# Order of VectorE's work in the attention part: a group's queries and keys behind the posterior product of a later group

## The chip, the cores and the metric

The kernel runs on one core of a Trainium2 chip. The metric is the device time of one launch in microseconds (us), taken as the median of three runs. A lower time is better. The engines are called TensorE (PE in the profile), VectorE (DVE), ScalarE (ACT), GpSimd (POOL) and SyncE (SP, which only issues DMAs here).

## What is computed

One layer of three parts, with a residual around the second and the third. The first part aligns 32 pairs of token sequences of 128 (a soft alignment by dynamic programming) and gives the gradient of its score, a 128 x 128 matrix for each pair. The second part is attention over these matrices, and the third is a mixture of eight experts with two chosen for each token:

```
h = tok_ref(x, itok)                       # 32 x 128 x 128: soft alignment, gradient
h = h + attn_ref(layernorm(h))             # attention (below)
h = h + ffn_ref(layernorm(h))              # 8 experts, top 2
# attn_ref: 8 heads of 16; one scalar query and key per head and token
Q = einsum('bthd,hd->bht', xh, Wq);  K = einsum('bthd,hd->bht', xh, Wk)
A = -(Q[:, :, :, None] - K[:, :, None, :]) ** 2
P = softmax(A / 4);  O = P @ V;  result = O @ Wm + input
```

## The kernel before

The program is one block per engine, with waits on semaphores between the engines written by hand. Each engine executes its instructions in the order in which they stand. After the alignment comes attention. It handles the 32 matrices one per *step* (`n`), in 8 *groups* of 4 matrices (`q`). All engines walk through the same `STEPS_OF_ATTENTION` (from -18 to 72), and each engine's loop names the pieces of work of a step in a fixed order. `front(piece, n, at)` runs a piece for the group that the table `FRONT[at]` puts at step `n`, `back` does the same with the table `BACK`, `quad(piece, n, ahead)` runs a piece once per group when `n + ahead` is a multiple of 4, and `pair(piece, n, ahead)` runs it for matrix `n + ahead` in every step.

The pieces that matter here, with the engine and the line under which the profile shows them:

- *logs* (`log_posterior`, VectorE, L1460) and *product* (`posterior`, VectorE, L1468 and L1470): they make the input matrices of a group from the loaded rows of the alignment; ScalarE's exponential (L1030) is between them.
- *first moments* (L1474 to L1484) and *first norms* (`first_norms`, L1491 to L1508): layer norm of the group. GpSimd's `inputs_normed` (L1260) works from the scales that the first norms write.
- *queries and keys* (`queries_keys`, VectorE, L1516, L1518, L1520): three instructions, from a projection that TensorE left in PSUM and ScalarE's rounded copy of it (L1059). GpSimd's `keys_of_heads` (L1268) then spreads the keys over the heads into `kx`, and that is what the score matmuls read.
- *scores* (`distances`, TensorE, L758), *squares* (`square`, ScalarE, L1064), *minima* (`nearest`, VectorE, L1525) and *exponentials* (ScalarE, L1071) of one matrix. TensorE issues the scores of matrix n + 2 first in step n, and ScalarE begins the step with their square, so whatever stands behind these two on their engines waits with them.
- *transposes* (TensorE, L781), copied out of PSUM by ScalarE (L1077, L1079) and, for odd matrices, VectorE (`turned`, L1531); then *weighted sums* (TensorE, L787 and L791).
- once per group: *numerators* (ScalarE, L1084 and L1085), *denominators* (VectorE reciprocal, L1536), *spread* (TensorE, L801), *normalise* (VectorE, L1540), *merge* (TensorE, L809), *residual* (VectorE, L1546), and for the experts `choose_first` and `choose_second` (from L1563), `read_ranks` (L1586), `places` (from L1593) and `gate_weights`.

`FRONT['keys']` is (-5, 1, 5, 8, 12, 16, 20, 24): queries and keys of group 1 stand in step 1, of group 2 in step 5, and so on. The scores of group q's first matrix stand in step 4q - 2, so for groups 1 and 2 this is the step right behind that of their queries and keys, and for groups 3, 4 and 5 it is two steps later. After step 33 the expert tiles follow, and each engine's loop runs into them in the same order.

Of the kernel before, what the change touches and what calls it, by code (L numbers as in the profile page):

```python
# [5 lines left out]
def tower(nc, tok_x, tok_y, we_t, w_proj, b_proj, w_gap, b_gap, iota66, wqk_pl, wv_bd, w_m, w_g, w_up, v_up, w_down,  # L6
# [27 lines left out]
    with ctx:  # L34
# [364 lines left out]
        for i in range(BLKS):  # L399
# [3 lines left out]
            for e in range(ROWS + LAG):  # L403
# [4 lines left out]
                if of_x:  # L408
# [9 lines left out]
                     keys=(-5, 1, 5, 8, 12, 16, 20, 24))  # L418

        def front(piece, n, at):  # L420
            if n in FRONT[at]:
                piece(FRONT[at].index(n))

        def pair(piece, n, ahead):
            if 0 <= n + ahead < NB:
                piece(n + ahead)

        def quad(piece, n, ahead):
            if (n + ahead) % 4 == 0 and 0 <= n + ahead < NB:
                piece((n + ahead) // 4)  # L430
# [16 lines left out]
        def back(piece, n, at):  # L447
            if n in BACK[at]:
                piece(BACK[at].index(n))
# [862 lines left out]
        def _(dve):  # L1312
# [225 lines left out]
            def normalise(q):  # L1538
                dve.wait_ge(s_bc, q + 1)
                V_.tensor_tensor(ont[q % 2][:, T:5 * T], ont[q % 2][:, T:5 * T], ps[:, 1, :], ALU.mult).then_inc(s_on, 1)  # L1540
# [201 lines left out]
            def up_weights_of(k):  # L1742

                if k in (0, EARLY, MIDDLE):
                    dve.wait_ge(s_wu, 16 * CHUNKS)
                    dve.wait_ge(s_table, (0, EARLY, MIDDLE).index(k) + 1)
                e = dve.value_load(tili[0:1, 1, k:k + 1], min_val=0, max_val=NX - 1)
                need(dve, s_up, 2 * k - 2)
                V_.tensor_copy(wtile[k % 2][:, 1, :], vup[:, bass.ds(e, 1), :].rearrange("p e f -> p (e f)")).then_inc(s_wv, 1)  # L1749

            def dve_tile(k, c, w, tail=0):
                if tail < 1:
                    up_weights_of(k + 1)
                if tail < 2:
                    hidden(k, c)
                if tail < 2:
                    destination(k, c, w)

            for n in STEPS_OF_ATTENTION:
                k = n - START  # L1760
                if 0 <= k < UNROLLED:
                    dve_tile(k, k % 4, k % YR)
                if n == START + 1:
                    normalise(NQ - 1)
                pair(nearest, n, 2)
                back(read_ranks, n, 'read')
                front(queries_keys, n, 'keys')
                quad(residual, n, -7)
                back(second_moments, n, 'moments')
                front(log_posterior, n, 'logs')  # L1770
                pair(turned, n, 0)
                if n < START:
                    quad(normalise, n, -5)
                back(second_norms, n, 'norms')
                back(choose_first, n, 'first')
                back(choose_second, n, 'second')
                front(first_norms, n, 'norms')
                front(posterior, n, 'product')
                front(first_moments, n, 'moments')
                quad(denominators, n, -4)  # L1780
                back(places, n, 'read')
                back(gate_weights, n, 'weights')
                for at, part in ((0, table_constants), (TABLE_AT, early_counts), (TABLE_AT, early_tiles),
                                 (NB + 9, early_done), (NB + 10, middle_counts), (NB + 12, middle_tiles),
                                 (NB + 14, middle_done), (NB + 18, whole_tiles), (NB + 24, all_counts),
                                 (NB + 25, last_counts), (NB + 26, last_tiles), (NB + 27, last_rows)):
                    if n == at:
                        part()
                if n == START - 1:
                    up_weights_of(0)  # L1790
# [71 lines left out]
```

## Time and profile before

| what | value |
|---|---|
| median of 3 runs | 621.52 us (618.83 to 622.29) |
| span of the profiled execution | 642.8 us |
| VectorE busy | 448.4 us (70% of the span) |
| ScalarE busy | 394.3 us (61%) |
| TensorE matmuls busy | 373.1 us (58%) |
| GpSimd busy | 303.5 us (47%) |
| alignment | up to about 186 us from the span's start |
| attention | about 186 to 385 us |
| expert tiles | about 385 to 640 us |

The profiled execution is 21.3 us longer than the median run. All positions below are microseconds from the start of the profiled span. A row of the timeline gives start, duration, engine, line, operation, output and inputs, and in brackets how long the engine sat idle before it and which work ended that wait. A duration of an instruction overlaps by some 0.1 us with the start of the next on the same engine, so a chain on one engine is best read from start to start.

### The profile page before, as it was taken

Reading aid. Unit: us, or ns where it says so; the run is one execution under the profiler, and the core shown is the slowest. Engines: PE = TensorE matmul, PEld = TensorE weight load, DVE = VectorE, ACT = ScalarE, POOL = GpSimd, SP = SyncE. Lnnn points to the kernel's source line nnn. Section 1 sums busy time; section 2 is a strip of 40 time slices with the busy share of each in tenths; the row PEclk is TensorE's granted clock in tenths of the full one; section 3 lists DMA queues with packets and bytes.
Section 4 is the critical chain, followed back from the end, with each engine's and each line's share of the span. In section 5 each row is a group of like instructions: output and inputs, shape, how many; then the busy total and the mean of one; then the engine's idle time right before and its main releaser. Section 6 shows DMA issues by size and latency. Waiting matters only on the chain.

```text
span 642.8 us, 14076 instructions
## 1 busy us (share of the span) xinstructions
PE 373.1 (58%) x3595; PEld 326.1 (51%) x3595; DVE 448.4 (70%) x1539; ACT 394.3 (61%) x1176; POOL 303.5 (47%) x478
## 2 busy tenths in 40 slices
PE   3300000000004787877797767998888789999990
PEld 2200000000002565665566557887887789988990
DVE  4499999999957679899977745667656234343662
ACT  3266666665724888898888925556544446555650
POOL 1097979797923112132365440343454545444331
PEclk9999999999999988888888879899999989999996
DMA  5279855141664333352010010111222221214544
GB/s 113 48 143 179 150 109 106 21 87 35 150 153 130 101 116 116 113 150 73 18 35 27 30 47 14 34 48 43 52 59 64 72 58 56 59 53 117 150 131 114
DMA packets 113292, 54.26 MB, mean 84 GB/s; under 512 B 57102, under 2 KB 108942, under 8 KB 113061
## 3 DMA queue, kind: packets, MB, share of 16 engines
q1 hardware_dynamic: 103758, 43.49, 29.0%
q0 software_dynamic: 4320, 8.47, 4.0%
q10 hardware_dynamic: 5136, 1.41, 1.0%
q8 instruction: 31, 0.51, 0.3%
q14 instruction: 47, 0.38, 0.2%
HBM read 29.61 MB, written 24.19 MB: 84 GB/s over the span
## 4 chain that ended last, share of the span: by engine, by line
PE 34%; DVE 27%; issue 12%; ACT 10%; POOL 5%; DMA 5%; another core or an unknown queue 2%; SPq 1%; ACTq 1%; DVEq 1%; POOLq 0%
PE ps L859 18%; PE ps L869 7%; DVE D L1392 5%; POOL D L1213 3%; ACT sq L1071 3%; DVE D L1380 3%; DVE D L1402 2%; DVE ps L1371 2%; PE ps L781 2%; DMA D<-in_tok_x 2%; DVE mn L1525 2%; POOL D L1205 1%; PE ps L791 1%; PE ps L787 1%
## 5 line engine op out<-in xcount | busy, mean ns | idle before, releaser
L859 PE MATMUL ps<-xcol,wspace 128*128 128x128 f32 x1136 | 144.1, 281 | 20.5 <-ACT xcol L1103 15.9
L859 PEld LDWEIGHTS ps<-xcol,wspace 128*128 128x128 f32 x1136 | 134.7, 194 | 25.0 <-ACT xcol L1103 19.0
L1732 DVE TENSOR_TENSOR sq<-sq,ps 128x512 f32<-128x512 f32 x71 | 48.8, 687 | 86.9 <-PE ps L859 43.5
L1253 POOL DMA_INDIRECT xd_dram<-pay,slot x64 | 62.5, 977 | 94.2 <-ACT sq L1109 66.6
L1292 POOL DMA_INDIRECT y_dram<-ybuf,dest x71 | 69.9, 984 | 74.3 <-ACT ybuf L1117 49.5
L1213 POOL TENSOR_TENSOR D<-D 128x256 f32<-128x256 f32 x130 | 95.0, 733 | 0.0
L731 PE MATMUL ps<-zdiag,ones_f 32*128 32x32 f32 x2 | 0.6, 405 | 160.9 <-DVE zdiag L1448 160.9
L731 PEld LDWEIGHTS ps<-zdiag,ones_f 32*128 32x128 f32 x2 | 0.5, 304 | 161.2 <-DVE zdiag L1448 161.2
L1071 ACT ACTIVATE sq<-sq,mn 128x128 f32<-128x128 f32 x256 | 78.0, 393 | 0.0
L869 PE MATMUL ps<-wdn,sq 128*128 x568 | 77.0, 280 | 1.7 <-ACT ybuf L1117 1.6
L1109 ACT ACTIVATE sq<-ps 128x512 f32<-128x512 f32 x71 | 42.3, 596 | 52.6 <-PE ps L859 52.5
L869 PEld LDWEIGHTS ps<-wdn,sq 128*128 128x128 f32 x568 | 70.2, 195 | 2.5 <-issue 2.3
L977 ACT ACTIVATE D<-D 64x2 f32<-64x2 f32 (+1 forms) x154 | 31.1, 202 | 53.4 <-DVE D L1392 42.3
L1205 POOL TENSOR_TENSOR D<-D 128x64 f32<-128x64 f32 x130 | 39.9, 307 | 47.1 <-DVE D L1392 46.3
L781 PE MATMUL ps<-eye_sb,sq 128*128 128x128 f32 x256 | 42.9, 322 | 32.5 <-DVE pt L1531 19.2
L1402 DVE TENSOR_TENSOR_SCAN D<-ps,D 128x128 f32<-128x128 f32 x130 | 59.4, 457 | 1.1 <-DVE D L1380 0.3
L781 PEld LDWEIGHTS ps<-eye_sb,sq 128*128 128x128 f32 x256 | 34.6, 166 | 45.9 <-issue 37.3
L1117 ACT ACTIVATE ybuf<-ps,rowgate 128x128 f32<-128x128 f32 x71 | 26.0, 366 | 41.8 <-PE ps L869 33.4
L1392 DVE TENSOR_TENSOR_SCAN D<-ps,D 128x64 f32<-128x64 f32 x130 | 44.2, 340 | 8.4 <-DMA D<-th_dram 7.7
L1525 DVE TENSOR_REDUCE mn<-sq 128x8 f32<-128x1024 f32 x32 | 38.8, 1212 | 13.9 <-ACT sq L1064 11.1
L1126 ACT ACTIVATE wspace<-wspace 128x512 f32 x71 | 44.7, 630 | 3.7 <-PE ps L859 0.7
L1749 DVE COPY wspace<-wspace 128x512 f32 x71 | 31.1, 438 | 20.6 <-issue 9.2
(223 smaller groups left out, 816.1 us busy)
## 6 DMA issues: line engine op xcount, KB each, us to landing
stage<-xd_dram SPq DMA_DIRECT2D x71, 65.0 KB
D<-th_dram SPq DMA_DIRECT2D x14, 208.0 KB, 5.0
g_dram<-D SPq DMA_DIRECT2D x14, 208.0 KB, 4.6
x_dram<-D SPq DMA_DIRECT2D x14, 208.0 KB, 4.7
wspace<-in_w_up SPq DMA_DIRECT2D x8, 256.0 KB, 3.9
wspace<-in_v_up SPq DMA_DIRECT2D x8, 256.0 KB, 4.8
wdn<-in_w_down SPq DMA_DIRECT2D x8, 256.0 KB, 5.1
out<-thf SPq DMA_DIRECT2D x8, 256.0 KB
```

The costliest lines, as they stand in the source:

```text
L781: last = nc.tensor.transpose(ps[:, 5 + h // 4, T * (h % 4):T * (h % 4) + T], sq[n % 3][:, T * h:T * h + T], eye_sb[:])
L859: m = nc.tensor.matmul(ps[:, 3 + half, T * n:T * n + T], w[:, T * n:T * n + T], xcol[c % 2], start=True, stop=True)
L869: m = nc.tensor.matmul(ps[:, 7, 0:E], hid[c % 2][:, T * n:T * n + T], wdn[:, bass.ds(e, 1), n, :].rearrange("p e n -> p (e n)"), start=(n ...
L1071: m = nc.scalar.activation(v, v, ACT.Exp, bias=mn[:, n % 3, h:h + 1], scale=-1.0)
L1205: pool.tensor_tensor(N[:, s % RING, :], cells(M, slot_of(i, k + 1), 1, H + 1), TH[:, s, :], ALU.add).then_inc(s_gauge, 1)
L1213: pool.tensor_tensor(C3[:, k, :, :].rearrange("p (r d) c -> p r d c", d=2), bass.AP(tensor=m.tensor, offset=m.offset, ap=[m.ap[0], [H + 1, ...
L1253: pool.indirect_dma_start(xd_dram, bass.IndirectOffsetOnAxis(slot[:, q, j, k:k + 1], 0), pay[q % 3][:, k, j, :], None).then_inc(s_sc[2 * k ...
L1292: pool.indirect_dma_start(y_dram, bass.IndirectOffsetOnAxis(dest[:, w:w + 1], 0), yrow[w], None, bounds_check=2 * NB * T - 1, oob_is_err=F ...
L1392: nc.vector.tensor_tensor_scan(row(M, at), above(k), TH[:, s, :], cells(M, at, 0, 1), ALU.max, ALU.subtract).then_inc(s_row, 1)
L1402: nc.vector.tensor_tensor_scan(XP[:, k + 1, 2:PAIRS], weights_of(s)[:, 2, :], U[:, k % 2, :], linear(k + 1, 0), ALU.mult, ALU.add).then_in ...
L1525: V_.tensor_reduce(mn[:, n % 3, :], sq[n % 3][:].rearrange("p (h s) -> p h s", s=T), AX.X, ALU.min).then_inc(s_mn, 1)
L1732: V_.tensor_tensor(hid[c % 2], act_up[c % 2], ps[:, 4, :], ALU.mult).then_inc(s_hid, 1)
```

## The change

One line of VectorE's loop moves. In each step, `queries_keys` stood behind the minima and `read_ranks`, ahead of the residual. It now stands behind the posterior product and ahead of the first moments.

```
                 pair(nearest, n, 2)
                 back(read_ranks, n, 'read')
-                front(queries_keys, n, 'keys')
                 quad(residual, n, -7)
                 back(second_moments, n, 'moments')
                 front(log_posterior, n, 'logs')
                 pair(turned, n, 0)
                 if n < START:
                     quad(normalise, n, -5)
...
                 front(first_norms, n, 'norms')
                 front(posterior, n, 'product')
+                front(queries_keys, n, 'keys')
                 front(first_moments, n, 'moments')
                 quad(denominators, n, -4)
                 back(places, n, 'read')
```

What it moves past depends on which pieces the tables put in the same step:

| step | group of the keys | now ahead of its queries and keys |
|---|---|---|
| -5 | 0 | nothing |
| 1 | 1 | turned copy of matrix 1 |
| 5 | 2 | logs of group 4, turned copy of matrix 5, normalise of group 0, first norms of group 3 |
| 8 | 3 | logs of group 5, first norms of group 4 |
| 12 | 4 | product of group 6 |
| 16 | 5 | product of group 7 |
| 20, 24 | 6, 7 | nothing |

## Rows read from the trace of the kernel before

**Rows 1.** Busy by stretch: length, PE, PEld, DVE, ACT, POOL, granted clock, DMA, GB/s.
```profile
254.00:261.00 7.00, 5.14 (x54) 3.63 (x50) 6.86 (x19) 6.97 (x22) 3.87 (x5) 0.50 0.00 1
...
306.00:322.00 16.00, 11.46 (x141) 8.94 (x143) 15.21 (x57) 13.63 (x39) 6.63 (x9) 0.87 0.06 18
```

**Rows 2.** Timeline, all engines, steps 5 to 7 (group 2's queries and keys).
```profile
237.62 0.34 DVE L1516 SCALAR_TENSOR_TENSOR qk_x<-qk_hi,rowc_sb,ps 128x128 f32<-128x128 f32 x1
...
238.52 2.77 DVE L1460 SCALAR_TENSOR_TENSOR h0q<-h0q,nvt,gb 128x128 f32<-128x128 f32 x4
238.69 1.93 POOL L1268 TENSOR_TENSOR kx<-qk_k,mask_sb 128x1024 fp32r<-128x1024 f32 x1 [12.85 <-DVE qk_k L1520]
...
239.26 1.16 PE L801 MATMUL ps<-rden,heads_sb 128*128 128x128 f32 x8
240.67 0.73 PE L758 MATMUL ps<-kx,qs 32*128 32x512 f32 x2 [0.25 <-POOL kx L1268]
...
241.44 1.02 ACT L1064 ACTIVATE sq<-ps 128x1024 f32<-128x1024 f32 x1 [1.66 <-PE ps L758]
241.82 0.67 DVE L1540 TENSOR_TENSOR ont<-ont,ps 128x512 f32<-128x512 f32 x1
242.14 1.06 PE L781 MATMUL ps<-eye_sb,sq 128*128 128x128 f32 x8 [0.74 <-DVE pt L1531]
...
242.41 0.15 DVE L1491 SCALAR_TENSOR_TENSOR nwt<-r 128x8 f32<-128x8 f32 x1
...
244.18 1.21 DVE L1525 TENSOR_REDUCE mn<-sq 128x8 f32<-128x1024 f32 x1
244.32 0.66 PE L738 MATMUL ps<-eye_sb,xn 128*128 128x128 f32 x4
...
245.80 0.73 PE L758 MATMUL ps<-kx,qs 32*128 32x512 f32 x2
...
246.69 1.01 ACT L1064 ACTIVATE sq<-ps 128x1024 f32<-128x1024 f32 x1
```

**Rows 3.** Timeline, step 1 and the scores behind it (group 1).
```profile
216.36 0.69 DVE L1531 COPY pt<-ps 128x512 f32<-128x512 f32 x1
...
218.48 1.22 PE L758 MATMUL ps<-kx,qs 32*128 32x512 f32 x2 [1.09 <-POOL kx L1268]
```

**Rows 4.** Timeline, TensorE with half-clock durations, and the scores that follow.
```profile
341.93 1.94 PE L781 MATMUL ps<-eye_sb,sq 128*128 128x128 f32 x8 [2.85 <-DVE pt L1531]
...
345.42 0.73 PE L758 MATMUL ps<-kx,qs 32*128 32x512 f32 x2
```

**Rows 5.** Timeline, the same VectorE operations with GpSimd idle.
```profile
228.31 0.69 DVE L1470 TENSOR_TENSOR h0q<-xf,h0q 128x512 f32<-128x512 f32 x1
...
268.97 1.12 DVE L1460 SCALAR_TENSOR_TENSOR h0q<-h0q,nvt,gb 128x128 f32<-128x128 f32 x4
```

**Rows 6.** Timeline, step 9: transposes and normalise of group 1.
```profile
258.00 1.94 PE L781 MATMUL ps<-eye_sb,sq 128*128 128x128 f32 x8 [1.86 <-ACT ont L1085]
...
263.99 0.69 DVE L1540 TENSOR_TENSOR ont<-ont,ps 128x512 f32<-128x512 f32 x1 [1.71 <-PE ps L801]
```

**Rows 7.** Timeline, step 12 and the minima of step 13.
```profile
279.98 2.27 DVE L1470 TENSOR_TENSOR h0q<-xf,h0q 128x512 f32<-128x512 f32 x1
...
281.23 1.01 ACT L1064 ACTIVATE sq<-ps 128x1024 f32<-128x1024 f32 x1
...
283.03 1.15 DVE L1525 TENSOR_REDUCE mn<-sq 128x8 f32<-128x1024 f32 x1
```

**Rows 8.** Timeline, step 16: queries and keys of group 5, and places.
```profile
300.24 0.33 DVE L1516 SCALAR_TENSOR_TENSOR qk_x<-qk_hi,rowc_sb,ps 128x128 f32<-128x128 f32 x1
...
304.90 0.15 DVE L1593 TENSOR_TENSOR ohk<-ohk,rank 128x64 f32<-128x64 f32 x1
```

**Rows 9.** Timeline, step 20: a reciprocal beside GpSimd's `kx`.
```profile
324.48 1.91 POOL L1268 TENSOR_TENSOR kx<-qk_k,mask_sb 128x1024 fp32r<-128x1024 f32 x1
...
325.58 0.95 DVE L1536 RECIPROCAL rden<-ont 128x128 f32<-128x128 f32 x1 [2.36 <-ACT ont L1084]
```

More of the change, by code:

```diff
@@ L1766, in _ @@
                 back(read_ranks, n, 'read')
-                front(queries_keys, n, 'keys')
                 quad(residual, n, -7)
@@ L1778, in _ @@
                 front(posterior, n, 'product')
+                front(queries_keys, n, 'keys')
                 front(first_moments, n, 'moments')
```

## Prediction, made before the changed kernel ran

> **What bounds the kernel now.** The change touches attention alone, so the first view is the timeline of all engines across attention, cut where the moved piece stands. The last part of it reads like a kernel bound by VectorE: from 306 to 322 it is busy 15.21 of 16.00 us [rows 1]. The part around step 5 reads otherwise [rows 2]. Group 2's keys start on VectorE at 237.62, GpSimd's multiplication into `kx` starts 1.07 later and takes 1.93, the scores of matrix 8 follow at 240.67, and ScalarE, which had nothing left to do, starts their square at 241.44 after 1.66 of waiting. TensorE waited only 0.25 for `kx`, since it had the spread of group 0 (239.26, 1.16 long) to do until then. So the chain keys, `kx`, scores, square sets ScalarE's start of step 6, and it has no slack. The second view is the same timeline at steps 1, 8, 12 and 16, for what stands behind the queries and keys there.
>
> **A cost of the present order that the change removes.** Beside `kx`, VectorE's next operation with two inputs from SBUF is slow. The four instructions of logs take 2.77 in step 5 [rows 2] and 1.12 with GpSimd idle [rows 5]: 1.65 lost. The second half of the product takes 2.27 in step 12 [rows 7] and 0.69 with GpSimd idle [rows 5]: 1.58 lost. The first pattern stands twice (steps 5 and 8), the second twice among the moved groups (steps 12 and 16). That is up to 2 x 1.65 + 2 x 1.58 = 6.5 us of VectorE's time. No instruction is added or removed, and the moved ones issue no DMA.
>
> **Step 1.** Only the turned copy of matrix 1 goes ahead, 0.69 by its own row, some 0.6 from start to start [rows 3]. The scores behind had waited 1.09 for `kx` [rows 3], so the whole of it reaches them: +0.6 to +0.7, and I take **+0.7**.
>
> **Step 5, the large term.** Now logs, turned, normalise of group 0 and first norms of group 3 run ahead of group 2's keys. From 237.62, logs undisturbed need 1.1 and turned 0.7, until 239.4. Then comes a wait that was hidden before: normalise needs the spread, which TensorE ends at 239.26 + 1.16 = 240.42 [rows 2]. Behind this wait on VectorE now stand the first norms and the keys, and behind the keys GpSimd's `kx`, TensorE's scores and ScalarE's square. Normalise takes 242.41 - 241.82 = 0.59 and first norms 244.18 - 242.41 = 1.77 [rows 2]. The keys start at 240.42 + 0.08 + 0.59 + 1.77 = 242.86 (0.08 for the semaphore), 5.24 later than before. `kx`, scores and square move by the same 5.24: the scores of matrix 8 from 240.67 to 245.91, the square from 241.44 to 246.68. ScalarE and TensorE can't do anything else meanwhile, since both begin their step with this matrix. VectorE idles too, because its next piece is the minima of that same matrix.
>
> How much of it is left at the next matrix? On ScalarE the square of matrix 9 starts 246.69 - 241.44 = 5.25 behind that of matrix 8 with no pause [rows 2], so by ScalarE alone the loss stays 5.24: the low end. On TensorE the way from the transposes (242.14) to the scores of matrix 9 (245.80) is 3.66 at full clock [rows 2]. But TensorE will have been idle from 240.42 to 245.91, 5.5 us. After a gap of 2.85 at step 24 the same eight transposes take 1.94 in place of 1.06 [rows 2, 4], which is what they take where the granted clock is 0.50, the lower of its two levels of 1.2 and 2.4 GHz [rows 1, 6]. From there to the next scores it is 345.42 - 341.93 = 3.49 [rows 4], against 244.32 - 242.14 = 2.18 for the same transposes and weighted sums at full clock [rows 2]: 1.31 more. So the scores of matrix 9 start at 245.91 + 0.77 + 3.66 + 1.31 = 251.65 (0.77 is scores to square at full clock, 241.44 - 240.67), and the square 246.69 - 245.80 = 0.89 behind that, at 252.54: 5.85 later than 246.69. If the scores themselves are at half clock too, 1.22 in place of 0.73 [rows 2, 3], it is 0.5 more, 6.3. I take **+5.85**, since the gap ahead is twice that of the row; bounds 5.2 and 6.3. VectorE's minima of matrix 9 wait for this square, and the rest of step 7 on VectorE is a chain without idle time, so the loss goes on.
>
> GpSimd's `inputs_normed` of group 3 stands behind `kx` in its own order and ends some 2.5 later, and SyncE's loads for group 5 wait for that. They are first needed by the logs of step 8, over two steps on, so I cost this at nothing. If that cover were gone, VectorE's logs would wait for the load, at most those 2.5.
>
> **Step 8.** Logs of group 5 and first norms of group 4 go ahead of group 3's keys. The logs save 1.65, and the keys have two steps until their scores. But in step 9 normalise of group 1 already waits 1.71 for TensorE's spread, and that chain begins with transposes that waited 1.86 for ScalarE's numerators, not for VectorE [rows 6]. The time saved becomes a longer wait there. I take **0**; bound -1.65, if that chain begins earlier too.
>
> **Step 12.** The product goes ahead of group 4's keys and saves 1.58. The minima of step 13, at 283.03, can't start ahead of the end of their square, 281.23 + 1.01 = 282.24 [rows 7]. So **-0.7** is kept; bounds -1.58 and 0.
>
> **Step 16.** Product, keys, then denominators and places. The product's two halves, at 0.69 each [rows 5], would end at 300.24 + 1.38 = 301.62 [rows 5, 8]; `kx` starts 1.07 behind the keys' start, at 302.69, and ends 1.93 on, at 304.62 [rows 2]. The reciprocal is not slowed beside `kx` (0.95 in step 20 [rows 9]), but the first instruction of places, now at 304.90 [rows 8], has two inputs from SBUF, and the trace shows none so small beside `kx`. If blocked until 304.62, the gain is 0.3; if not, it starts at 301.62 + 0.90 (keys, 238.52 - 237.62) + 0.95 = 303.47, and the gain is 1.4 [rows 2, 9]. I take **-0.3**, by the two large two-input operations that were blocked to `kx`'s end [rows 2, 7]. The Trainium skill, "SBUF", section "Who interferes with whom", says that a VectorE instruction with two SBUF inputs contends with a GpSimd instruction that reads SBUF, whatever its size; by that the gain is 0.3, and this trace agrees for the large ones (2.27 against 0.69).
>
> Groups 0, 6 and 7 meet nothing new.
>
> **Sum.** 0.7 + 5.85 + 0 - 0.7 - 0.3 = +5.5 us. The profiled execution would go from 642.8 to 648.3. Every later piece follows from attention's results, so I carry the same 5.5 to the median: 621.5 + 5.5 = **627.0**. All lower ends together give 0.6 + 5.2 - 1.65 - 1.58 - 1.4 = +1.2 (622.7), all upper ends 0.7 + 6.3 = +7.0 (628.5). The three runs spread 3.5 us, so the likeliest case's own range is 622.5 to 630.
>
> **Rivals.** (a) *The later savings are kept in full.* If VectorE sets the pace from step 8 on, steps 8, 12 and 16 give back 1.65 + 1.58 + 1.4 = 4.6 of the 6.55, which leaves +1.9: 623.4. For it speaks VectorE's nearly gapless stretch [rows 1]; against it, the wait of 1.71 in step 9 [rows 6]. It is decided by whether normalise in step 9 comes earlier. (b) *Faster: the wait at step 5 is caught up.* Its place is steps 6 to 16: if ScalarE and TensorE run with reserve and VectorE's sum of work alone sets the end of attention, the stall at step 5 is filled by work that VectorE has done ahead, and what counts is the 6.5 of slowed operations: 621.5 + 0.7 - 6.5 = 615.7. It holds from the point where the square of matrix 9 is at most as late as now, 246.69. Against it speaks ScalarE's gapless 5.25 between the squares of 8 and 9 and its 6.97 busy of 7.00 in 254 to 261 [rows 1, 2]. The Trainium skill, "Perfetto Trace Analysis", section "Identifying the Most-Contended Engine", says to optimize the engine with the highest occupancy first; by that rule VectorE's saved time would be the result, and the rows of step 5 speak against it. (c) *The late start costs more*, when half clock lasts through the next group as well: another 1.3 twice, over 630.
>
> **How the numbers follow.** Forecast 0.70, (a) 0.18, (b) 0.07, (c) 0.05. The measurement can tell about 0.5%, 3.1 us, from no change, so slower means above 624.6 and faster below 618.4. Slower: (c) and nearly all of the forecast, 0.73. Faster 0.07. Within: 0.20, that is (a) and the forecast's low end. The range from 621.5 to 630 holds the forecast and (a) and leaves out (b) and (c).
>
> **What would show it.** In the new profile: group 2's keys start behind normalise and first norms, some 5 later against the minima of step 5; ScalarE's wait ahead of the square of matrix 8 grows from 1.66 to near 7; the next transposes take 1.94; logs in steps 5 and 8 take 1.1, the products of steps 12 and 16 0.7; the wait of normalise in step 9 grows. The prediction is wrong if the square of matrix 9 isn't 5 later, or if a later stage loses a wait of that size.

## The result, and the profile after

The changed kernel takes 627.72 us (626.39 to 630.50, 6 runs) against 621.51 before (618.83 to 622.29, 6 runs). The ratio is 1.0116, with a 95% interval of 1.0092 to 1.0139: slower by 7.2 us (5.7 to 8.6), while the two medians lie 6.2 apart. The forecast was 627.0, slower by 5.5, which is just below that interval.

The timeline of the changed kernel around step 5, all engines, answers to [rows 2]. Its attention starts 0.28 later in the span, and up to step 5 it is 0.57 behind (minima of matrix 7 at 237.06 in place of 236.49).

```profile
238.20 1.13 DVE L1460 SCALAR_TENSOR_TENSOR h0q<-h0q,nvt,gb 128x128 f32<-128x128 f32 x4
...
239.71 1.16 PE L801 MATMUL ps<-rden,heads_sb 128*128 128x128 f32 x8
240.90 0.69 DVE L1540 TENSOR_TENSOR ont<-ont,ps 128x512 f32<-128x512 f32 x1 [0.97 <-PE ps L801]
...
243.28 0.34 DVE L1516 SCALAR_TENSOR_TENSOR qk_x<-qk_hi,rowc_sb,ps 128x128 f32<-128x128 f32 x1
244.34 1.89 POOL L1268 TENSOR_TENSOR kx<-qk_k,mask_sb 128x1024 fp32r<-128x1024 f32 x1 [17.51 <-DVE qk_k L1520]
...
246.29 1.22 PE L758 MATMUL ps<-kx,qs 32*128 32x512 f32 x2 [5.42 <-POOL kx L1268]
...
247.44 1.97 PE L781 MATMUL ps<-eye_sb,sq 128*128 128x128 f32 x8
247.54 1.03 ACT L1064 ACTIVATE sq<-ps 128x1024 f32<-128x1024 f32 x1 [7.20 <-PE ps L758]
248.60 1.22 DVE L1525 TENSOR_REDUCE mn<-sq 128x8 f32<-128x1024 f32 x1 [4.35 <-ACT sq L1064]
...
251.20 1.12 PE L738 MATMUL ps<-eye_sb,xn 128*128 128x128 f32 x4
...
252.11 1.49 PE L809 MATMUL ps<-wm_sb,ont 128*128 128x128 f32 x8
...
253.53 0.73 PE L758 MATMUL ps<-kx,qs 32*128 32x512 f32 x2
...
254.29 1.02 ACT L1064 ACTIVATE sq<-ps 128x1024 f32<-128x1024 f32 x1 [1.39 <-PE ps L758]
```

The logs now take 1.13 in place of 2.77, so the removed cost is gone. But normalise waits 0.97 for the spread, the keys start 5.66 later than in [rows 2] (5.09 once the 0.57 is taken off), TensorE waits 5.42 for `kx`, ScalarE 7.20 for the scores, and VectorE itself 4.35 for the square. Behind the gap TensorE's rows are long: 1.97, 1.12 and 1.49 where [rows 2] have 1.06, 0.66 and (not shown there) 1.06. The granted clock from 246.2 to 253.5 is 0.53, so TensorE ran at the lower of its two levels for nearly all of that stretch.

The timeline of the changed kernel at steps 1, 9, 12, 13 and 16, for [rows 3, 6, 7, 8]:

```profile
215.84 0.69 DVE L1531 COPY pt<-ps 128x512 f32<-128x512 f32 x1
...
219.46 1.22 PE L758 MATMUL ps<-kx,qs 32*128 32x512 f32 x2 [1.79 <-POOL kx L1268]
...
265.61 1.06 PE L781 MATMUL ps<-eye_sb,sq 128*128 128x128 f32 x8 [1.65 <-ACT ont L1085]
...
270.81 0.69 DVE L1540 TENSOR_TENSOR ont<-ont,ps 128x512 f32<-128x512 f32 x1 [2.25 <-PE ps L801]
...
285.90 0.69 DVE L1470 TENSOR_TENSOR h0q<-xf,h0q 128x512 f32<-128x512 f32 x1
...
289.10 1.22 DVE L1525 TENSOR_REDUCE mn<-sq 128x8 f32<-128x1024 f32 x1 [0.45 <-ACT sq L1064]
...
308.77 1.90 POOL L1268 TENSOR_TENSOR kx<-qk_k,mask_sb 128x1024 fp32r<-128x1024 f32 x1 [2.59 <-DVE qk_k L1520]
308.81 0.95 DVE L1536 RECIPROCAL rden<-ont 128x128 f32<-128x128 f32 x1
309.68 1.06 DVE L1593 TENSOR_TENSOR ohk<-ohk,rank 128x64 f32<-128x64 f32 x1
```

Step 1 costs 219.46 - 218.48 - 0.28 = 0.70. In step 12 the product is down to 0.69, but the minima behind it wait 0.45 for their square. In step 16 the first instruction of places, 0.15 in [rows 8], takes 1.06: it ends at 310.74, just behind `kx` at 308.77 + 1.90 = 310.67. It has taken over the place of the blocked product.

How far each stage's minima lie behind the first profile of before, all aligned at the minima of matrix 0 (the repeated profiles are of further executions of the same two kernels, explained below):

| minima of matrix | before, second profile | after | after, second profile |
|---|---|---|---|
| 4 (step 2) | 0.00 | +0.70 | +0.21 |
| 7 (step 5) | -1.07 | +0.29 | -0.84 |
| 8 (step 6) | -1.07 | +4.14 | +1.93 |
| 9 (step 7) | +1.26 | +7.33 | +5.30 |
| 12 (step 10) | +0.46 | +6.53 | +4.51 |
| 15 (step 13) | +0.46 | +5.79 | +3.76 |
| 19 (step 17) | +0.45 | +5.41 | +3.38 |
| 31 (step 29) | +0.12 | +6.17 | +1.54 |

Each column is a single execution, and executions of one kernel differ: the second profile of after is of one that took 622.46 us (the six of that repeat lie between 622.46 and 628.10), and the second of before is of one that took 622.74. So the profiles show the order of events and the waits, and the size of the change is read from the medians.

### The profile page after: what moved, and what is told of

Same layout as the page of the kernel before. It is cut to its first block, busy times and chain, and to the rows that moved or that the text cites. A ratio compares the mean times of both kernels' runs of the same rounds, so it can differ in the third digit from the quotient of the medians.

```text
span 625.3 us, 14076 instructions
## 1 busy us (share of the span) xinstructions
PE 369.1 (59%) x3595; PEld 326.3 (52%) x3595; DVE 445.9 (71%) x1539; ACT 396.2 (63%) x1176; POOL 303.4 (49%) x478
## 3 DMA queue, kind: packets, MB, share of 16 engines
q10 hardware_dynamic: 5136, 1.41, 1.1%
## 4 chain that ended last, share of the span: by engine, by line
PE 35%; DVE 26%; issue 13%; ACT 10%; POOL 7%; DMA 6%; SPq 2%; DVEq 0%; ACTq 0%; POOLq 0%
PE ps L859 18%; PE ps L869 9%; DVE D L1392 5%; ACT sq L1071 4%; POOL D L1213 3%; DVE D L1380 3%; DVE ps L1371 3%; DVE D L1402 2%; DMA D<-in_tok_x 2%; ACT sq L1064 2%; POOL D L1205 1%; DVE mn L1525 1%; PE ps L781 1%; PE ps L848 1%; PE ps L758 1%
```

## The experiments

In all of them the theory is that of late scores: what counts is how long group 2's scores, and with them ScalarE's and TensorE's step 6, wait for the keys. The rival is that VectorE's own time counts, so that the freed 1.6 us per group come back. Each kernel ran beside the kernel before on the same chip, where before had medians of 620.4 to 620.8. A number in us is (ratio - 1) x 620.4.

| kernel | ratio | 95% interval | us |
|---|---|---|---|
| step 5 alone | 1.0080 | 1.0052 to 1.0109 | +5.0 |
| all but step 5 | 0.9982 | 0.9961 to 1.0003 | -1.1 |
| steps 8, 12, 16 alone | 0.9981 | 0.9960 to 1.0003 | -1.2 |
| step 5, only behind logs and turned copy | 1.0030 | 1.0005 to 1.0056 | +1.9 |
| changed, TensorE's gap filled | 1.0070 | 1.0045 to 1.0095 | +4.3 |
| changed, again | 1.0099 | 1.0064 to 1.0135 | +6.1 |
| changed, gap filled, again | 1.0056 | 1.0035 to 1.0078 | +3.5 |
| steps 1 and 5 ahead of the minima | 0.9974 | 0.9953 to 0.9996 | -1.6 |
| the same, with 8, 12, 16 late | 0.9969 | 0.9947 to 0.9990 | -1.9 |

### The change in parts

Step 5 alone, then all but step 5, then steps 8, 12 and 16 alone. The old place keeps the groups that aren't named, the new one takes those that are:

```
+                if n not in (5,):                # second run (1, 8, 12, 16), third (8, 12, 16)
                     front(queries_keys, n, 'keys')
...
                 front(posterior, n, 'product')
+                if n in (5,):
+                    front(queries_keys, n, 'keys')
```

> Only group 2's queries and keys (step 5) stand at the late place; all other groups as before. Theory of the late scores: the square of matrix 9 comes 7.0 us later than before, as in the changed kernel without its 0.7 of step 1, and some 0.8 of it comes back by step 9 because TensorE's transposes run at full clock there: +6.2 us, about 627.7. Rival of VectorE's pace: the slowed logs are gone (-1.65) and the wait is filled later, so the time is 620 to 622.

> All groups of the change but group 2: steps 1, 8, 12 and 16 late, step 5 as before. Theory of the late scores: +0.7 (step 1), 0 to -1.4 (step 8), -0.75 (step 12), -0.45 (step 16), so -0.5 to -1.9: 619.6 to 621.0. Rival, in which VectorE sets the pace from step 8 on: +0.7 - 1.65 - 1.58 - 1.43 = -4.0: 617.5.

> Only steps 8, 12 and 16 late (groups 3, 4 and 5, whose scores stand two steps on). Theory of the late scores: -0.75 - 0.45 and 0 to -1.4 for step 8, so -1.2 to -2.6: 618.9 to 620.3. Rival, in which VectorE sets the pace from step 8 on: -4.6, 616.9. Against the run without step 5 alone it tells what the turned copy of step 1 costs: 0.7.

Step 5 alone measured +5.0, somewhat under the 6.2 expected, and the rival's 620 to 622 lies outside its interval (623.6 to 627.2). All but step 5 measured -1.1 and the three late groups alone -1.2: both within what the theory gave, though neither can be told from no change, and the rival's 617.5 and 616.9 lie below both intervals (618.0 and 617.9 at the low end). So the loss sits in step 5, and of the 4.6 that VectorE was to save in steps 8, 12 and 16 at most 2.5 arrive. The 0.7 of step 1 can't be read from the difference of the last two, since it is below what they resolve; the profile has it.

The traces of these kernels show one thing more. In four of the seven profiles in which step 16 is late (those of all but step 5, of the filled kernel twice, and of the last row of the table), the minima of matrix 20 come some 1.4 later again, 5.4 behind those of matrix 19 in place of 3.9, at a granted clock of 0.86 in place of 1.00. In the five profiles with step 16 in its old place four show nothing of this and one shows 0.8. So not even the 0.45 that step 16 saves arrives in every execution.

### How much of step 5's list hurts

```
                 pair(turned, n, 0)
+                if n == 5:
+                    front(queries_keys, n, 'keys')
                 if n < START:
                     quad(normalise, n, -5)
```

> The kernel before, with group 2's queries and keys (step 5) behind the logs and the turned copy, but ahead of normalise and first norms. Theory of the late scores: the loss is what stands ahead of the keys. Logs and turned copy are 1.7, so the square of matrix 8 comes 1.7 later and that of matrix 9 1.7 to 2.5 later; the slowed logs cost nothing any more: +1 to +2.5 in all, 622.5 to 624. If the place behind the logs alone were what hurts, the loss would be that of the changed kernel, +6; if the freed port time counted, the time would be 1.65 - 0 below before, 620.

+1.9 (0.3 to 3.5), in the middle of what the theory gave, with the +6 and the 620 of the other two readings outside the interval; the loss of the change does not come from leaving the old place as such. It grows with what stands ahead of the keys. The timeline of this kernel, VectorE and GpSimd in step 5:

```profile
239.21 0.34 DVE L1516 SCALAR_TENSOR_TENSOR qk_x<-qk_hi,rowc_sb,ps 128x128 f32<-128x128 f32 x1
240.27 1.90 POOL L1268 TENSOR_TENSOR kx<-qk_k,mask_sb 128x1024 fp32r<-128x1024 f32 x1 [14.24 <-DVE qk_k L1520]
240.34 0.69 DVE L1540 TENSOR_TENSOR ont<-ont,ps 128x512 f32<-128x512 f32 x1
...
243.47 1.02 ACT L1064 ACTIVATE sq<-ps 128x1024 f32<-128x1024 f32 x1 [3.75 <-PE ps L758]
```

ScalarE's wait is 3.75, between the 1.66 of [rows 2] and the 7.20 above. Normalise stands beside `kx` and keeps its 0.69: one of its two inputs comes from PSUM.

### TensorE's clock behind the gap

The changed kernel with TensorE kept busy between the spread of step 5 and the late scores:

```
                 quad(spread, n, -5)
+                if n == 5:
+                    for _ in range(36):
+                        nc.tensor.transpose(ps[:, 0, 0:T], eye_sb[:], eye_sb[:])
```

> The changed kernel, with 36 transposes of the unit matrix on TensorE behind the spread of group 0 in step 5, into a PSUM bank that nobody reads then: work that fills most of TensorE's 5.4 us of waiting for the late scores. The keys come as late as in the changed kernel (the square of matrix 8 some 5.1 later than before, counted from the same start). If half clock behind the wait makes the loss of 5.1 grow to 7.0 at the square of matrix 9, then here the eight transposes behind the scores take 1.06, not 1.97, and the square of matrix 9 comes 5.25 to 5.6 behind that of matrix 8, not 6.75. If something else than the clock stretches it, the distance stays 6.75. The time: 1.2 below the changed kernel's at most, since 0.8 of the loss came back in step 9 anyway.

The timeline of the filled kernel, TensorE and ScalarE (its lines are numbered 3 higher from there on):

```profile
240.47 4.09 PE L904 MATMUL ps<-eye_sb 128*128 128x128 f32 x36
...
246.07 0.73 PE L758 MATMUL ps<-kx,qs 32*128 32x512 f32 x2 [1.50 <-POOL kx L1271]
...
246.72 1.09 PE L781 MATMUL ps<-eye_sb,sq 128*128 128x128 f32 x8
246.83 1.03 ACT L1067 ACTIVATE sq<-ps 128x1024 f32<-128x1024 f32 x1 [6.64 <-PE ps L758]
...
249.25 1.06 PE L809 MATMUL ps<-wm_sb,ont 128*128 128x128 f32 x8
...
252.09 1.01 ACT L1067 ACTIVATE sq<-ps 128x1024 f32<-128x1024 f32 x1
```

The keys are as late as in the changed kernel, but the scores take 0.73, the transposes 1.09 and the merge 1.06, and the squares of matrices 8 and 9 stand 252.09 - 246.83 = 5.26 apart in place of 254.29 - 247.54 = 6.75. The granted clock is 1.00 from 246.0 to 252.0, against 0.53 in the changed kernel's step. So the half clock is what stretched step 6. The time came down to +4.3, by more than the 1.2 that I had expected, though not measured beside the changed kernel, and the clock before the change had still to be seen:

> The kernel before, unchanged, for a second profile. In the first one the positions from 372 to 379 show TensorE waiting up to 1.0 us ahead of single matmuls for nothing that the profile names, and the span was 642.8 us against a median of 621.5; the changed kernel's profile has a span of 625.3 us. If the 642.8 was one disturbed execution, this span lies near 619 us, and attention up to the minima of matrix 23 lies where it did in the first profile.

The span is 620.9 us, so the 642.8 was one disturbed execution: of the 21.9 between them, 3.8 lie ahead of the first expert matmul (387.48 and 383.70), where TensorE had waited from 372 to 379, and the rest in the expert tiles. The second half of the expectation failed: attention does not lie where it did. The timeline of before, second profile, TensorE and ScalarE in step 6:

```profile
240.27 1.01 PE L758 MATMUL ps<-kx,qs 32*128 32x512 f32 x2 [1.82 <-POOL kx L1268]
...
241.32 1.02 ACT L1064 ACTIVATE sq<-ps 128x1024 f32<-128x1024 f32 x1 [1.95 <-PE ps L758]
...
241.75 1.94 PE L781 MATMUL ps<-eye_sb,sq 128*128 128x128 f32 x8 [0.46 <-DVE pt L1531]
...
246.39 1.53 PE L809 MATMUL ps<-wm_sb,ont 128*128 128x128 f32 x8
...
248.61 1.02 ACT L1064 ACTIVATE sq<-ps 128x1024 f32<-128x1024 f32 x1 [1.93 <-PE ps L758]
```

The very transposes that took 1.06 in [rows 2] take 1.94 here, and the squares are 7.29 apart in place of 5.25, in the same kernel. The busy table of the stretch from 240 to 248, with the granted clock behind the five engines, has 1.00 in the first profile of before and 0.57 in the second:

```profile
240.00:248.00 8.00, 6.77 (x80) 5.05 (x83) 6.84 (x18) 6.56 (x15) 2.56 (x5) 1.00 0.17 52
...
240.00:248.00 8.00, 7.27 (x55) 5.62 (x56) 6.17 (x17) 5.36 (x13) 2.15 (x5) 0.57 0.23 67
```

So half clock in step 6 happens without the change too, and it can't be booked to the change in full. Nor is it independent of the change. The squares of matrices 8 and 9 stand 5.25, 7.29, 5.26 and 5.25 apart in the four profiles with step 5's keys at the old place (before twice, all but step 5, steps 8, 12 and 16 alone), 6.75, 6.93 and 5.90 in the three with them at the new place and the gap not filled, and 5.26 and 5.25 in the two with it filled.

> The changed kernel, unchanged, beside the filled one on the same chip. The parts measured alone came to +5.0 (step 5 alone) and -1.1 (all but step 5), together +3.9, while the whole had measured +7.2. If parts and whole add up, this run gives +4 to +5.5; if late keys in step 1 and step 5 together cost more than each alone, it stays at +6 to +8. In the profile of before run a second time, TensorE's transposes behind the scores of matrix 8 took 1.94, not 1.06, so single profiles differ by 1 to 2 us there in every kernel.

> The changed kernel with the 36 filling transposes once more, beside the changed kernel on the same chip. If half clock behind the wait for the late scores is what made the loss of 5.1 grow to 7.0, this is 1 to 3 us below the changed kernel; if the lower time of the first filled run was a matter of the day, the two are alike within 0.5.

On the same chip the changed kernel gave 626.54 us and the filled one 623.98: the filling is worth 2.6 here and was worth some 3 before, within the 1 to 3 expected. But the two intervals overlap, so this pair alone doesn't resolve the gain; what is shown is that the filling keeps step 6 at full clock. The repeat of the changed kernel, +6.1, agrees with the first +7.2 and lies above the sum of the parts, 5.0 - 1.1 = +3.9; the intervals reach each other, and whether the parts add up stays open.

### The other way round

If late scores cost, earlier ones should gain:

```
+                if n in (1, 5):
+                    front(queries_keys, n, 'keys')
                 pair(nearest, n, 2)
                 back(read_ranks, n, 'read')
+                if n not in (1, 5, 8, 12, 16):   # the run without late groups: (1, 5)
                     front(queries_keys, n, 'keys')
...
                 front(posterior, n, 'product')
+                if n in (8, 12, 16):             # not in the run without late groups
+                    front(queries_keys, n, 'keys')
```

> The other way round where the scores are near: queries and keys of steps 1 and 5 stand ahead of the minima, and those of steps 8, 12 and 16 behind the product as in the change. Theory of the late scores: in step 1 ScalarE's copy is ready at 214.4 and the keys start 1.0 earlier, in step 5 it is ready at 237.0 and they start 0.6 earlier; the squares behind had waited 2.52 and 1.66, so both are gained, and the minima that are put off feed exponentials that start 5 us later anyway. With -1.2 to -2.6 from the other three: -2.8 to -4.2, 617.3 to 618.7, below both kernels. Rival: the minima put off by 1.0 delay the exponentials, and the gain of 1.6 is lost: 619 to 620.5.

> The kernel before, with the queries and keys of steps 1 and 5 ahead of the minima; steps 8, 12 and 16 as before. By the late scores theory the two earlier starts are worth 1.0 and 0.6: 618.8 to 620. If the gain of the mixed order (617.4) came from steps 8, 12 and 16 alone, this is no faster than before, 620 to 621; then the run with those three alone (619.7) should have had it, and it measured -0.7.

The timeline of the first of the two, step 1:

```profile
214.74 0.35 DVE L1516 SCALAR_TENSOR_TENSOR qk_x<-qk_hi,rowc_sb,ps 128x128 f32<-128x128 f32 x1 [2.78 <-ACT qk_hi L1059]
215.64 1.21 DVE L1525 TENSOR_REDUCE mn<-sq 128x8 f32<-128x1024 f32 x1
...
218.70 1.02 ACT L1064 ACTIVATE sq<-ps 128x1024 f32<-128x1024 f32 x1 [1.25 <-PE ps L758]
```

The same square in the first profile of before:

```profile
219.73 1.02 ACT L1064 ACTIVATE sq<-ps 128x1024 f32<-128x1024 f32 x1 [2.52 <-PE ps L758]
```

The keys run in time in which VectorE had idled, and ScalarE's wait for the scores is 1.25 in place of 2.52. With steps 8, 12 and 16 late the kernel takes 617.41 us and is faster than both, though by 1.9 (0.6 to 3.3), less than the 2.8 to 4.2 expected; that interval also reaches into the rival's 619 to 620.5. Without the late groups it is 618.31, faster by 1.6 (0.2 to 2.9). So the early places gain by themselves. What the three late groups add to them, 0.3 by these two ratios and 1.2 where they were measured alone, is not resolved.

## Why the prediction came out, and where it missed

**Step 1** was +0.7, and in both profiles after the scores start 0.70 later. In the second they take 0.73 in place of 1.22, so that only 0.21 reaches the minima: the clock again, as below. In the first, 0.29 of the 0.70 is left at matrix 7.

**Step 5.** The chain was as worked out: the wait of normalise for the spread (0.97), then first norms, keys, `kx`, scores, square, with nothing for ScalarE and TensorE to do meanwhile. The keys were to be 5.24 late and are 5.09. ScalarE's wait was to grow to near 7 and is 7.20. The wait for the spread hangs on the clock as well: in the second profile of after the transposes ahead of the spread take 1.06 in place of 1.94, normalise doesn't wait, and the keys are 4.0 late. The loads of group 5, put at nothing, did cost nothing: the logs of step 8 start at 261.93 without a wait.

**The term that missed** is the half clock behind the gap. I put 1.31 on TensorE's way from the transposes to the scores of matrix 9, and so +5.85 at the square of matrix 9, with 6.3 as the upper bound. Against the first profile of before it is 254.29 - 246.69 - 0.57 = +7.0, beyond that bound, because the scores, the turning of the tokens and the merge ran at half clock too. And the base was wrong as well: I took the full-clock 5.25 of one execution for the kernel's own, and the second has 7.29. Against that one the clock adds nothing. The prediction had named a sign of its being wrong: that the square of matrix 9 isn't 5 later. Counted from the minima of matrix 7, it is 7.0 later in the first profile of after against the first of before, but 4.7 against the second of before, and 3.8 between the two second profiles. A sign read from single executions could not decide this; the medians and the run with step 5 alone do. How much of the loss is clock on average is not settled; the 2.6 between the filled and the changed kernel on the same chip, with overlapping intervals, is the nearest measure of it.

**Step 8** was to give 0 and did, by another way than the single comparison suggests. The minima of matrix 11 come 1.41 earlier, normalise's wait grows from 1.71 to 2.25, and 0.8 seems to stay at matrix 12. But from the square of matrix 9 to that of 12 it is 17.18 after and 17.17 in the second profile of before; only the first had 17.96, with the transposes of step 9 at 1.94. **Step 12** gave 0.75 for the 0.7 predicted. **Step 16** gave 0.45 for 0.3, with places blocked as assumed. The Trainium skill, "SBUF — State Buffer", section "Who interferes with whom", says that a VectorE instruction with two SBUF inputs contends with a GpSimd instruction that reads SBUF. This trace agrees for a small operation as well: 128x64 with two SBUF inputs took 1.06 in place of 0.15.

**The sum** of +5.5 came near the measured +7.2 (5.7 to 8.6) and +6.1 (4.0 to 8.4), just outside the first interval and inside the second. That it came so near is partly luck: its large term was too small against one profile of before and too large against the other. The step from the profiled execution to the median was mistaken: the 21.3 us were no property of being profiled, since the second profile of before has a span of 620.9.

**The rivals.** (a), the later savings kept in full, falls with the runs without step 5: -1.1 and -1.2 where it had -4.0 and -4.6. (b), that VectorE's sum of work decides, falls with the result: VectorE's busy time went from 448.4 and 450.7 us in the two profiles before to 445.9 and 445.4 in those after, and the kernel became slower. The Trainium skill, "Perfetto Trace Analysis", section "Identifying the Most-Contended Engine", says to optimize the engine with the highest occupancy first. Taken alone, that would have pointed the wrong way here: less work on VectorE, the engine with the highest share in the page of before (70%), came with a slower kernel, and a wait between engines decided. (c) did not come: the median stays under 630, and in the table after's distance falls from matrix 9 to matrix 19 (+7.33 to +5.41) in place of growing.

## What to carry to other kernels

Before a piece is moved behind others on its engine, follow what it feeds, not what it costs: three instructions of 1 us set the start of the next step on two other engines, and the time ahead of them was paid about in full (1.7 us of work ahead of the keys cost 1.9, with an interval of 0.3 to 3.5; a delay of some 5 cost 5.0, with 3.2 to 6.8). Where the consumer is two steps away the same move cost nothing that these runs resolve, so one order for all groups was the fault. The fastest kernel measured here puts the urgent groups first and the others late, though that the late ones help is not shown. Removing a slowed instruction from a busy engine gained little here, because the engine's next piece waited for something else.

## What the runs showed of the hardware

The same eight transposes at the same place of the same kernel took 1.06 in one execution and 1.94 in another, at granted clocks of 1.00 and 0.57 from 240 to 248: the start of the next square moved by 2.0 with it (7.29 against 5.25), and so much is uncertain in a term that is taken from one profile of this place. 36 transposes that compute nothing, set into a gap of 5.4 us, kept the next step at full clock (granted clock 1.00) in both profiles. Beside the changed kernel the filled one had a median 2.6 us lower; whether that is the size of the gain the overlapping intervals leave open. Beside GpSimd's multiplication a reciprocal (0.95), a reduction to minima and an operation with one input from PSUM (0.69) kept their time, while every operation with two SBUF inputs that started beside it was held until its end. Two more things stand in the traces. One input is no safeguard: in the five profiles with step 1 late a TENSOR_SCALAR of 128x4 with one SBUF input (L1479) took 0.77 to 0.78 in place of 0.17 and ended with `kx`. And who starts first matters: where the product's first half (L1468, two SBUF inputs) had started some 0.17 ahead of `kx`, it kept its 0.68 and `kx` took 2.27 in place of 1.90.
